# Four graph layers on one core: the order of ScalarE's and VectorE's work, the store's queue and the bias matmuls

## The chip, the cores and the metric

One core of a Trainium2 chip runs the kernel. The metric is the device time of one execution in microseconds. Three executions were timed. Four layers of a graph network are applied in turn to 16 graphs of 512 nodes with 128 features each; all graphs and all four layers are in the one launch.

## The reference

```python
x = layernorm(x + L0(x, adj))      # attention over rows
x = layernorm(x + L1(x, adj))      # attention over columns, elu
x = layernorm(x + L2(x, adj))      # attention over rows, elu, with a bias
x = layernorm(x + L3(x, adj))      # sum over neighbours per relation

# L0, L2:  h = x W (+ b);  e[i,j] = leaky_relu(h_i.a1 + h_j.a2)
#          alpha = softmax_j(where(adj, e, -1e9));  out = alpha h   (L2: elu)
# L1:      the same with softmax over i
# L3:      sum over r in 1..4 of ((adj == r) x) W_r + bias
```

Shapes: x is 16 x 512 x 128 float32 and adj is 16 x 512 x 512 int32 that holds only 0 and 1, so of the four relations only the first has entries. The kernel checks that on the way and has a second path (`redo`) for other inputs, which does not run here.

## The kernel before

A work item is one graph in one layer; item number n is 16 times the layer plus the graph, so items 0 to 15 are layer 0, 16 to 31 layer 1 (softmax over columns), 32 to 47 layer 2 and 48 to 63 layer 3 (the relation layer). Every engine has one instruction stream, written out by a Python loop over slots. In slot n an engine does its share for several items at once: `at(k)` is item n + k. So in slot n of the attention layers TensorE attends for item n, projects item n + 3 and transposes item n + 4. Nothing plans the order: an engine works through its stream as written and waits for counting semaphores, so the order of the calls inside a slot function is the order on the engine.

The steps that the change and the prediction touch, by their names:

- TensorE, attention slot: `next_transpose` (line 413, x of item n + 4), `spread_max` (line 456), `spread_rows` (line 473), `project` (lines 429 to 438, item n + 3), `attend` (line 486). In layer 2 `project_layer` begins with two matmuls in bf16 over 65 rows that put the bias into PSUM (lines 429 and 431): `rank_one` holds ones, `bias2_parts` holds three bf16 parts of the bias in rows 0, 32 and 64, twice for two chunks and once more times 512 for the mean of h. The float32 projections then add to it.
- ScalarE, attention slot: `elu` (item n - 1), `node_factors` (item n + 2, its first instruction is line 634 and waits for the maximum that VectorE reduced at line 866), `take_next` (copies h of item n + 3, lines 628 and 630, and xT of item n + 4, line 619, out of PSUM), and `take_norm` (line 690, four instructions that write the normalized X; item n - 3 in layers 0 and 2, item n - 2 in layer 1). A flag `near_column_layer` puts `take_next` ahead of `take_norm` in the slots in which item n + 1 or item n - 2 is of layer 1, and behind it in the others.
- VectorE, attention slot: `own_max` (line 861, waits for the copied h of item n + 3), `add_elu` (line 977), `finish` (line 983, the statistics), `aggregate` (line 990).
- GpSimd: `elu_low` (line 283), `mean` (line 234), `find_rstd` and `find_offset` (lines 265, 268, 273, 277), after which `take_norm` can run.
- Relation slot: ScalarE makes the middle bf16 part of x for item n + 3 (line 752), the high part for item n + 4 (line 759), copies the gathered sums of item n + 1 (line 766) and normalizes item n - 2 (line 690). VectorE makes the low part for item n + 3 (line 1049) and the rest for item n + 4 (line 1057), and then for item n - 1 the sum y (`take_out`, line 969), the statistics and their aggregate (lines 983, 990). `take_out` also waits until the normalization of the item two before has read the shared buffer of y. TensorE gathers for item n + 1 (line 518) and projects item n (line 531). SyncE stores each finished graph to HBM (line 193) when its normalization is done.

The relation slots begin while the attention slots of layer 2 still run; for slots 44 to 50 one slot holds both.

Of the kernel before, what the change touches and what calls it, by code (L numbers as in the profile page):

```python
# [6 lines left out]
BF16 = mybir.dt.bfloat16  # L7
# [5 lines left out]
P = 128  # L13
G = 16
N = 512
# [30 lines left out]
def build(nc, x, adj, adj_rows, w_in, w_out, a_in, b2, ab2, w3, b3, out):  # L46
    ctx = ExitStack()
    with ctx:
# [66 lines left out]
        bias2_hi = sb("bias2_hi", [P, 130], BF16)  # L115
        bias2_mid = sb("bias2_mid", [P, 130], BF16)
        bias2_rest = sb("bias2_rest", [P, 130])
        bias2_parts = sb("bias2_parts", [P, 260 + D], BF16)
        bias2_low = sb("bias2_low", [P, 130], BF16)
        rank_one = sb("rank_one", [P, P], BF16)  # L120
        bias2_col = sb("bias2_col", [P, 1])
        bias3 = sb("bias3", [P, D])
        ab2_sb = sb("ab2_sb", [P, 2])
# [52 lines left out]
        @block.sync  # L176
        def _(sp):

            def load_x(it):
                sp.dma_start(X[:, it.g, :, :], x[it.g, :, :, :]).then_inc(sem(f"x_in{it.g}"), 16)  # L180

            for n in range(G):
                if n >= 4:

                    sp.wait_ge(sem(f"mask_in{n - 3}"), 16)
                load_x(item(n))
            sp.dma_start(w_rel[:, :, :], w3.rearrange("r d o -> d r o")).then_inc(sem("w_late"), 16)
            sp.dma_start(bias3[:, :], b3.partition_broadcast(P)).then_inc(sem("w_late"), 16)

            for n in range(G * LAYERS, G * (LAYERS + 1)):  # L190
                it = item(n)
                sp.wait_ge(sem("x_new"), it.done)
                sp.dma_start(out[it.g, :, :, :], X[:, it.g, :, :]).then_inc(sem("out"), 16)
            sp.wait_ge(sem("out"), 16 * G)

            with sp.If(not_binary(sp)):
                with sp.Fori(0, G) as g:
                    settle(sp)

                    sp.wait_ge(sem("re_adj_free"), g + 1)  # L200
                    sp.dma_start(adj_in[:, :, :], adj[g, :, :, :]).then_inc(sem("re_in"), 16)
                    sp.dma_start(X[:, g, :, :], x[g, :, :, :]).then_inc(sem("re_in"), 16)
                    sp.wait_ge(sem("re_x"), g * (LAYERS + 1) + (LAYERS + 1))
                    sp.dma_start(out[g, :, :, :], X[:, g, :, :]).then_inc(sem("re_out"), 16)
                sp.wait_ge(sem("re_out"), 16 * G)
# [195 lines left out]
        def _(pe):  # L401
# [22 lines left out]
                transpose_x(X[:, it.g, :, :]).then_inc(sem("xT_ps"), 1)  # L424

            def project_layer(l, b):

                if l == 2:
                    pe.matmul(h_ps[:, 0, 0:260], rank_one[0:65, :], bias2_parts[0:65, 0:260],
                              start=True, stop=False)  # L430
                    pe.matmul(h_ps[:, 1, 0:260 + D], rank_one[0:65, :], bias2_parts[0:65, :],
                              start=True, stop=False)
                for c in range(C):
                    last = pe.matmul(h_chunk_ps(c, 130), xT[:, b, c * P:(c + 1) * P], wx[:, l, :],  # L434
                                     start=(l != 2), stop=(l != 2 or c == 1))
                if l in (0, 2):

                    last = pe.matmul(h_mean_ps, x_sum[:, b:b + 1].broadcast_to([P, P]), wx[:, l, 0:D],
                                     start=(l != 2), stop=True)
                return last  # L440

            def project(it):
# [156 lines left out]
        def _(act):  # L599
# [113 lines left out]
            def attention_slot(at, n):  # L713
                if at(1) and at(1).l == 1:
                    take_rows(at(1))
                if at(-1) and at(-1).l == 1:
                    elu(at(-1))
                if at(2) and at(2).l in (0, 2):
                    node_factors(at(2))
                if at(-1) and at(-1).l == 2:  # L720
                    elu(at(-1))
                near_column_layer = any(at(k) and at(k).l == 1 for k in (1, -2))
                if near_column_layer:
                    take_next(at)
                if at(-3) and at(-3).l != 1:
                    take_norm(at(-3))
                if at(-2) and at(-2).l == 1:
                    take_norm(at(-2))
                if not near_column_layer:
                    take_next(at)  # L730
                if at(2) and at(2).l == 1:
                    column_hinge(at(2))
                if n == G + 10:

                    act.wait_ge(sem("bias2"), 5)
                    for row, part in ((0, bias2_hi), (32, bias2_mid), (64, bias2_low)):
                        rows = slice(row, row + 1)
                        act.copy(bias2_parts[rows, 0:130], part[rows, :])
                        act.copy(bias2_parts[rows, 130:260], part[rows, :])
                        last = act.activation(bias2_parts[rows, 260:260 + D], part[rows, 0:D], ACT.Copy, scale=float(N))  # L740
                    last.then_inc(sem("bias2_parts"), 1)
                if n == -1:
                    act.wait_ge(sem("b2_ps"), 1)
                    act.copy(b2_a[:, :], o_ps[1][:, 0, 0:2]).then_inc(sem("b2_a"), 1)
                if at(0) and at(0).l == 0:
                    flag(at(0))

            def relation_slot(at, n):
                if at(3):
                    it = at(3)  # L750
                    act.wait_ge(sem("split_rest"), it.of_layer)
                    act.copy(split[:, it.r, 1, :, :], rest[:, it.b, :, :]).then_inc(sem("split_mid"), 1)  # L752
                if at(4):
                    it = at(4)
                    act.wait_ge(sem("x_new"), it.done - G)
                    if it.g >= 4:

                        act.wait_ge(sem("sums"), it.of_layer - 4)
                    act.copy(split[:, it.r, 0, :, :], X[:, it.g, :, :]).then_inc(sem("split_hi"), 1)
                if at(1):  # L760
                    it = at(1)
                    act.wait_ge(sem("sums"), it.of_layer)
                    if it.g >= 2:

                        act.wait_ge(sem("att"), it.done - 2)
                    act.copy(xT[:, it.b, :], sums_ps[it.b][:]).then_inc(sem("sum_taken"), 1)
                if at(-2):
                    it = at(-2)
                    take_norm(it)

            def redo():
                with act.Fori(0, G) as g:
# [75 lines left out]
        def _(dve):  # L848
            dve.memset(minus_half[:], -0.5)
            dve.memset(ones_bf[:], 1.0).then_inc(sem("ready"), 1)  # L850
            dve.memset(bias2_parts[:], 0.0)
            dve.memset(rank_one[:, :], 1.0)
            dve.memset(floor_col[:], FLOOR)
            for f, value in enumerate((1 - SLOPE, SLOPE - 1, -SLOPE, 1 - SLOPE, SLOPE)):
                dve.memset(shift_k[:, f:f + 1], value)
# [146 lines left out]
            def attention_slot(at, n):  # L1002
# [38 lines left out]
                if at(-1) and at(-1).l == 1:  # L1041
                    add_elu(at(-1))
                    finish(at(-1))
                    aggregate(at(-1))
            def relation_slot(at, n):
                if at(3):
                    it = at(3)
                    dve.wait_ge(sem("split_mid"), it.of_layer)
# [8 lines left out]
                    dve.tensor_tensor(rest[:, it.b, :, :], X[:, it.g, :, :], split[:, it.r, 0, :, :], ALU.subtract)\  # L1057
                        .then_inc(sem("split_rest"), 1)
                if at(-1):
                    take_out(at(-1))  # L1060
                    finish(at(-1))
                    aggregate(at(-1))
                if n == FLAG_SLOT:

# [164 lines left out]
```

## Time and profile before

| | |
|---|---|
| median of 3 executions | 442.65 us (441.46 to 443.04) |
| the profiled execution's own time | 442.65 us |
| its span, first to last instruction | 440.8 us |
| TensorE matmul busy | 366.6 us, 83% |
| VectorE busy | 368.5 us, 84% |
| ScalarE busy | 316.0 us, 72% |
| GpSimd busy | 294.1 us, 67% |
| mean granted clock of TensorE | 0.952 of full speed |

The span is 1.85 us shorter than the execution's time; what lies around the span is taken as fixed. No engine is busy for the whole span, and the shares are means over four layers with different limits, so the trace is read by stretches. Rows of the timeline give the start in us, the duration, the engine, the line, the operation and the names written and read; a number in brackets is how long the engine sat idle before, with the work that released it.

### The profile page before, as it was taken

The page shows a single profiled execution, that of the slowest core. Times are in us where ns is not written, and L with a number is a line of the kernel's source. Part 1 is how long each engine was busy: PE and PEld are TensorE (multiplying, and loading weights), DVE is VectorE, ACT ScalarE, POOL GpSimd, SP SyncE. Part 2 cuts the span into 40 slices and gives each one's busy share as a digit, 9 for nine tenths or more (in the row PEclk, how much of TensorE's full clock was granted, in tenths as well). Part 3 has the DMA queues.
Part 4 walks back from the last instruction along what each step waited for, and adds up shares of the span by engine and source line. Part 5 has one row for each costly group of instructions (what it writes and reads, how often), then busy time and mean ns, then how long its engine had stood idle before and what let it go on. Part 6 is the DMA issues. An engine that isn't in the chain of part 4 may idle for free. (4 is left out here: it accounts for less than half of the span.)

```text
span 440.8 us, 9222 instructions
## 1 busy us (share of the span) xinstructions
PE 366.6 (83%) x2770; PEld 326.6 (74%) x2777; DVE 368.5 (84%) x1406; ACT 316.0 (72%) x814; POOL 294.1 (67%) x430
## 2 busy tenths in 40 slices
PE   2689999999977776976787799899999789898860
PEld 1689999999877776876787799889888674454540
DVE  0067999999999999999999988889898987887862
ACT  2378999999855865655755867778787667877853
POOL 3226889977656644545463676888788867788782
PEclk9999999999988989898898999999999999999995
DMA  6999664000000000000000000000000000012122
GB/s 159 220 248 250 142 127 78 0 2 1 3 1 2 0 1 1 1 1 2 1 1 1 1 1 2 0 2 2 0 1 4 0 1 1 25 72 74 67 77 75
DMA packets 8756, 18.19 MB, mean 41 GB/s; under 512 B 1280, under 2 KB 2560, under 8 KB 8704
## 3 DMA queue, kind: packets, MB, share of 16 engines
q0 software_dynamic: 2304, 8.39, 10.0%
q1 hardware_dynamic: 5280, 8.72, 5.6%
q10 hardware_dynamic: 1120, 0.46, 0.5%
q8 instruction: 24, 0.39, 0.4%
q14 instruction: 28, 0.23, 0.2%
HBM read 21.76 MB, written 4.19 MB: 59 GB/s over the span
## 5 line engine op out<-in xcount | busy, mean ns | idle before, releaser
L486 PE MATMUL o_ps<-h_scaled,PT 128*128 128x129 f32 (+1 forms) x1536 | 190.3, 285 | 2.5 <-DVE PT L911 1.2
L486 PEld LDWEIGHTS o_ps<-h_scaled,PT 128*128 128x128 f32 x1536 | 186.2, 202 | 3.5 <-issue 1.7
L690 ACT ACTIVATE X<-y,offset,rstd 128x128 f32<-128x128 f32 x256 | 105.0, 481 | 47.9 <-POOL offset L277 47.9
L911 DVE SCALAR_TENSOR_TENSOR PT<-rows_ps,factors,MT 128x512 f32<-128x512 f32 x128 | 88.8, 737 | 0.6 <-PE rows_ps L473 0.2
L434 PE MATMUL h_ps<-wx,xT 128*128 128x130 f32 x384 | 58.8, 301 | 24.8 <-DVE smax L866 24.1
L434 PEld LDWEIGHTS h_ps<-wx,xT 128*128 128x128 f32 x384 | 52.5, 208 | 31.7 <-issue 31.5
L268 POOL TENSOR_TENSOR rstd<-var_eps,neg_half 128x4 f32<-128x4 f32 x64 | 68.9, 1077 | 5.0
L983 DVE BATCH_NORM_STATS2 stats<-y 128x6 f32<-128x128 f32 x256 | 56.0, 281 | 6.7 <-DVE y L963 0.5
L283 POOL TENSOR_TENSOR elu_exp<-elu_exp,X 128x512 f32<-128x512 f32 x32 | 40.8, 1274 | 15.0 <-ACT elu_exp L684 14.7
L258 POOL TENSOR_TENSOR h_scaled<-hx,factors 128x516 f32<-128x516 f32 x32 | 33.7, 1052 | 19.9 <-ACT factors L650 10.2
L906 DVE SCALAR_TENSOR_TENSOR PT<-MT,empty_col,edge 128x512 f32<-128x512 bf16 x64 | 44.3, 744 | 0.0
L258 POOL TENSOR_TENSOR h_scaled<-hx,col_tmp 128x512 f32<-128x512 f32 x16 | 16.7, 1046 | 40.9 <-DVE col_tmp L931 40.9
L889 DVE SCALAR_TENSOR_TENSOR edge<-q_rows,col_tmp,rows_ps 128x512 f32<-128x512 f32 x64 | 43.1, 736 | 0.2 <-ACT rows_ps L664 0.2
L234 POOL TENSOR_TENSOR mean_term<-h_mean,empty_row 128x512 f32<-128x512 f32 x32 | 38.3, 1196 | 7.4 <-DVE residual L963 7.3
L413 PE MATMUL xT_ps<-ident,X 128*128 128x128 f32 x192 | 31.1, 287 | 8.6 <-ACT xT L619 8.1
L265 POOL TENSOR_TENSOR var_eps<-mean_var,eps_tile 128x4 f32<-128x4 f32 x64 | 14.8, 231 | 26.2 <-DVE mean_var L990 25.7
L703 ACT ACTIVATE square_out<-MT,minus_half 128x2048 bf16<-128x2048 bf16 x16 | 32.0, 1999 | 0.0
L630 ACT COPY hx<-h_ps 128x520 f32<-128x520 f32 x48 | 27.8, 579 | 5.5 <-PE h_ps L434 5.3
L413 PEld LDWEIGHTS xT_ps<-ident,X 128*128 128x128 f32 x192 | 22.5, 145 | 11.6 <-ACT xT L619 10.9
L619 ACT ACTIVATE xT<-xT_ps 128x512 f32<-128x512 f32 x48 | 28.8, 601 | 1.3 <-PE xT_ps L413 1.3
L990 DVE BATCH_NORM_AGGREGATE mean_var<-stats 128x2 f32<-128x6 f32 x256 | 24.2, 156 | 3.7
L684 ACT ACTIVATE elu_exp<-elu_low_arg 128x512 f32<-128x512 f32 x32 | 20.2, 631 | 8.0 <-DVE y L977 5.8
(104 smaller groups left out, 596.0 us busy)
## 6 DMA issues: line engine op xcount, KB each, us to landing
MT<-adj_by_j POOLq DMA_DIRECT2D x16, 512.0 KB, 8.8
X<-x SPq DMA_DIRECT2D x16, 256.0 KB, 6.5
out<-X SPq DMA_DIRECT2D x16, 256.0 KB, 2.0
w_rel<-w SPq DMA_DIRECT2D x1, 256.0 KB, 5.1
w_back<-w_by_output ACTq DMA_DIRECT2D x1, 192.0 KB, 3.3
wx<-w_by_input ACTq DMA_DIRECT2D x1, 192.0 KB, 5.5
bias<-b ACTq DMA_DIRECT2D x1, 64.0 KB, 4.6
bias<-b SPq DMA_DIRECT2D x1, 64.0 KB, 5.8
```

Source lines behind the costliest of these rows:

```text
L234: pool.tensor_tensor(mean_term[:, it.b, :, :], h_mean[:, it.m, :].unsqueeze(1).broadcast_to([P, C, D]), empty_row[:, it.g, :].unsqueeze(2) ...
L258: pool.tensor_tensor(h_scaled[:, it.b, :, first:1 + D], hx[:, it.r, :, first:1 + D], by.unsqueeze(2).broadcast_to([P, C, 1 + D - first]), ...
L268: pool.tensor_tensor(rstd[:, it.b, :], var_eps[:, it.b, :], neg_half[:], ALU.pow)\
L283: pool.tensor_tensor(elu_exp[:, :, :], elu_exp[:, :, :], X[:, it.g, :, :], ALU.add)\
L413: last = pe.transpose(xT_ps[:, c * P:(c + 1) * P], rows[:, c, :], ident[:])
L434: last = pe.matmul(h_chunk_ps(c, 130), xT[:, b, c * P:(c + 1) * P], wx[:, l, :], start=(l != 2), stop=(l != 2 or c == 1))
L486: last = pe.matmul(o_ps[it.b][:, ic, first:1 + D], PT[:, it.b, jc, ic * P:(ic + 1) * P], h_scaled[:, it.b, jc, first:1 + D], start=(jc == ...
L690: last = act.activation(X[:, g, c, :], y[:, b, c, :], ACT.Identity, bias=offset[:, b, c:c + 1], scale=rstd[:, b, c:c + 1])
L889: dve.scalar_tensor_tensor(out=edge[:, c, :], in0=q_rows[:, :], scalar=col_tmp[:, it.b, WEIGHT, c:c + 1], in1=rows_ps[:], op0=ALU.mult, op ...
L906: dve.scalar_tensor_tensor(out=PT[:, it.b, c, :], in0=m, scalar=empty_col[:, it.g, c:c + 1], in1=edge[:, c, :], op0=ALU.max, op1=ALU.min, ...
L911: dve.scalar_tensor_tensor(out=PT[:, it.b, c, :], in0=rows_ps[:], scalar=factors[:, it.b, 1, c:c + 1], in1=m, op0=ALU.max, op1=ALU.mult, * ...
L983: last = dve.bn_stats(stats[:, c, :], y[:, b, c, :])
```

## The change

Five edits:

1. The bias of layer 2 is added by a bf16 matmul behind each float32 projection (130 columns, four times) and one behind the matmul for the mean (128 columns, with a second plane of `rank_one` that holds 512), in place of the two wide ones ahead of them.
2. `bias2_parts` therefore needs 130 columns: three small copies on ScalarE in place of nine.
3. The flag that puts `take_next` ahead of `take_norm` on ScalarE now looks only at item n + 1. That differs from before in slots 31, 32 and 33.
4. The stores are issued by ScalarE, each behind its normalization, and no longer by SyncE. ScalarE waits for its own semaphore of the normalization first.
5. In the relation slots VectorE does `take_out` and the statistics of item n - 1 ahead of the two split steps; the aggregate stays behind them.

```diff
-                if l == 2:
-                    pe.matmul(h_ps[:, 0, 0:260], rank_one[0:65, :], bias2_parts[0:65, 0:260],
-                              start=True, stop=False)
-                    pe.matmul(h_ps[:, 1, 0:260 + D], rank_one[0:65, :], bias2_parts[0:65, :],
-                              start=True, stop=False)
                 for c in range(C):
                     last = pe.matmul(h_chunk_ps(c, 130), xT[:, b, c * P:(c + 1) * P], wx[:, l, :],
-                                     start=(l != 2), stop=(l != 2 or c == 1))
+                                     start=True, stop=(l != 2))
+                    if l == 2:
+                        last = pe.matmul(h_chunk_ps(c, 130), rank_one[0:65, 0, :], bias2_parts[0:65, :],
+                                         start=False, stop=True)
                 if l in (0, 2):
                     last = pe.matmul(h_mean_ps, x_sum[:, b:b + 1].broadcast_to([P, P]), wx[:, l, 0:D],
-                                     start=(l != 2), stop=True)
+                                     start=True, stop=(l != 2))
+                    if l == 2:
+                        last = pe.matmul(h_mean_ps, rank_one[0:65, 1, :], bias2_parts[0:65, 0:D],
+                                         start=False, stop=True)
...
-                near_column_layer = any(at(k) and at(k).l == 1 for k in (1, -2))
-                if near_column_layer:
+                in_column_layer = at(1) and at(1).l == 1
+                if in_column_layer:
                     take_next(at)
                 if at(-3) and at(-3).l != 1:
                     take_norm(at(-3))
                 if at(-2) and at(-2).l == 1:
                     take_norm(at(-2))
-                if not near_column_layer:
+                if not in_column_layer:
                     take_next(at)
...
-                    for row, part in ((0, bias2_hi), (32, bias2_mid), (64, bias2_low)):
-                        rows = slice(row, row + 1)
-                        act.copy(bias2_parts[rows, 0:130], part[rows, :])
-                        act.copy(bias2_parts[rows, 130:260], part[rows, :])
-                        last = act.activation(bias2_parts[rows, 260:260 + D], part[rows, 0:D], ACT.Copy, scale=float(N))
-                    last.then_inc(sem("bias2_parts"), 1)
+                    act.copy(bias2_parts[0:1, :], bias2_hi[0:1, :])
+                    act.copy(bias2_parts[32:33, :], bias2_mid[32:33, :])
+                    act.copy(bias2_parts[64:65, :], bias2_low[64:65, :]).then_inc(sem("bias2_parts"), 1)
...
-            for n in range(G * LAYERS, G * (LAYERS + 1)):
-                it = item(n)
-                sp.wait_ge(sem("x_new"), it.done)
-                sp.dma_start(out[it.g, :, :, :], X[:, it.g, :, :]).then_inc(sem("out"), 16)
-            sp.wait_ge(sem("out"), 16 * G)
...
                     take_norm(it)
+                    act.wait_ge(sem("x_new"), it.done)
+                    act.dma_start(out[it.g, :, :, :], X[:, it.g, :, :]).then_inc(sem("out"), 16)
...
             def relation_slot(at, n):
+                if at(-1):
+                    take_out(at(-1))
+                    finish(at(-1))
                 if at(3):
...
                 if at(-1):
-                    take_out(at(-1))
-                    finish(at(-1))
                     aggregate(at(-1))
```

## Rows read from the trace of the kernel before

**Rows 1.** Chain that ended last: start, us, engine, tile, line, one relation slot.

```profile
390.64 0.68 DVE rest L1057
...
393.00 0.39 DVE mean_var L990 x4
...
393.74 1.43 POOL rstd L268
```

**Rows 2.** Timeline, ScalarE and weight loads in two relation slots.

```profile
391.42 1.65 ACT L690 ACTIVATE X<-y,offset,rstd 128x128 f32<-128x128 f32 x4 [0.42 <-POOL offset L277]
...
392.04 0.97 PEld L531 LDWEIGHTS o_ps<-w_rel,xT 128*128 128x128 f32 x8 [1.05 <-issue]
...
392.97 0.60 ACT L752 CAST split<-rest 128x512 bf16<-128x512 f32 x1
...
395.62 0.97 PEld L531 LDWEIGHTS o_ps<-w_rel,xT 128*128 128x128 f32 x8 [0.32 <-issue]
...
395.72 1.65 ACT L690 ACTIVATE X<-y,offset,rstd 128x128 f32<-128x128 f32 x4 [1.15 <-POOL offset L277]
```

**Rows 3.** Timeline, the relation stage's start and end.

```profile
372.08 1.65 ACT L690 ACTIVATE X<-y,offset,rstd 128x128 f32<-128x128 f32 x4 [1.02 <-POOL offset L277]
...
415.49 0.68 DVE L969 TENSOR_TENSOR y<-o_ps,residual 128x512 f32<-128x512 f32 x1
...
430.93 0.69 DVE L969 TENSOR_TENSOR y<-o_ps,residual 128x512 f32<-128x512 f32 x1 [0.84 <-issue]
...
434.99 1.65 ACT L690 ACTIVATE X<-y,offset,rstd 128x128 f32<-128x128 f32 x4 [1.34 <-POOL offset L277]
```

**Rows 4.** The stores' issues, ns min/median/max.

```profile
L193 SPq DMA_DIRECT2D out<-X x16: 340/340/347, 381.6 to 436.7; - x16
```

**Rows 5.** Timeline of the start: one issue of a load on ScalarE.

```profile
1.69 0.62 ACTq L603 DMA_DIRECT2D wx<-w_by_input  x1
```

**Rows 6.** Timeline, slots 31 to 34, where layer 2 begins.

```profile
255.19 0.15 DVE L861 TENSOR_REDUCE smax_own<-hx 128x1 f32<-128x4 f32 x1
...
256.61 1.65 ACT L690 ACTIVATE X<-y,offset,rstd 128x128 f32<-128x128 f32 x4 [2.17 <-POOL offset L277]
...
259.54 1.27 POOL L283 TENSOR_TENSOR elu_exp<-elu_exp,X 128x512 f32<-128x512 f32 x1 [0.83 <-ACT elu_exp L684]
...
263.62 1.65 ACT L690 ACTIVATE X<-y,offset,rstd 128x128 f32<-128x128 f32 x4 [1.59 <-POOL offset L277]
...
267.92 1.27 POOL L283 TENSOR_TENSOR elu_exp<-elu_exp,X 128x512 f32<-128x512 f32 x1 [0.61 <-ACT elu_exp L684]
...
271.00 1.65 ACT L690 ACTIVATE X<-y,offset,rstd 128x128 f32<-128x128 f32 x4 [1.92 <-POOL offset L277]
...
272.56 0.28 ACT L634 ACTIVATE shifts<-shift_k,smax 128x3 f32<-128x3 f32 x1
```

**Rows 7.** Timeline, one steady slot of layer 2.

```profile
300.50 1.63 ACT L690 ACTIVATE X<-y,offset,rstd 128x128 f32<-128x128 f32 x4
...
302.20 0.57 ACT L630 COPY hx<-h_ps 128x520 f32<-128x520 f32 x1
...
302.67 0.59 ACT L619 ACTIVATE xT<-xT_ps 128x512 f32<-128x512 f32 x1
...
303.40 0.42 PEld L413 LDWEIGHTS xT_ps<-ident,X 128*128 128x128 f32 x4 [0.48 <-ACT xT L619]
...
304.54 0.30 ACT L634 ACTIVATE shifts<-shift_k,smax 128x3 f32<-128x3 f32 x1 [1.18 <-DVE smax L866]
...
307.15 1.64 ACT L690 ACTIVATE X<-y,offset,rstd 128x128 f32<-128x128 f32 x4
```

**Rows 8.** Timeline, the bias matmuls and the projection behind them.

```profile
304.65 0.27 PE L429 MATMUL h_ps<-bias_parts,rank_one 65*128 65x260 bf16 x1
...
304.92 1.06 PE L434 MATMUL h_ps<-wx,xT 128*128 128x130 f32 x8
```

**Rows 9.** Timeline, one of the nine bias copies, slot 26.

```profile
217.36 0.29 ACT L739 COPY bias_parts<-bias_low 1x130 bf16<-1x130 bf16 x1
```

More of the change, by code:

```diff
@@ L117, in build @@
         bias2_rest = sb("bias2_rest", [P, 130])
-        bias2_parts = sb("bias2_parts", [P, 260 + D], BF16)
+        bias2_parts = sb("bias2_parts", [P, 130], BF16)
         bias2_low = sb("bias2_low", [P, 130], BF16)
-        rank_one = sb("rank_one", [P, P], BF16)
+        rank_one = sb("rank_one", [P, 2, P], BF16)
         bias2_col = sb("bias2_col", [P, 1])
@@ L188, in _ @@
             sp.dma_start(bias3[:, :], b3.partition_broadcast(P)).then_inc(sem("w_late"), 16)
-            for n in range(G * LAYERS, G * (LAYERS + 1)):
-                it = item(n)
-                sp.wait_ge(sem("x_new"), it.done)
-                sp.dma_start(out[it.g, :, :, :], X[:, it.g, :, :]).then_inc(sem("out"), 16)
-            sp.wait_ge(sem("out"), 16 * G)
             with sp.If(not_binary(sp)):
+                sp.wait_ge(sem("out"), 16 * G)
                 with sp.Fori(0, G) as g:
@@ L851, in _ @@
             dve.memset(bias2_parts[:], 0.0)
-            dve.memset(rank_one[:, :], 1.0)
+            dve.memset(rank_one[:, 0, :], 1.0)
+            dve.memset(rank_one[:, 1, :], float(N))
             dve.memset(floor_col[:], FLOOR)
```

## The prediction

> **What bounds the kernel now.** I read the chain that ended last first, then the timeline of the two stages that the edits touch, then the waits around the moved instructions.
>
> In the relation stage the chain goes round once in two slots [rows 1]: on VectorE the split step, the rest, y, the statistics and their aggregate; on GpSimd rstd; on ScalarE the four normalizations; then ScalarE's middle part of the split, for which VectorE's next split step waits. Normalizations of one parity start 7.88 us apart (two slots: 3.58 and 4.30 [rows 2]), so a slot costs 3.94. TensorE's eight projection weight loads start 3.58 us apart in the slot in which it doesn't wait [rows 2], which is its own floor.
>
> In steady layer 2 a slot costs 6.65 us (normalization to normalization [rows 7]), and the chain is ScalarE's whole slot plus the short way from the copy of xT through TensorE's transposes and VectorE's maximum back to ScalarE's first factor instruction: xT to that instruction is 1.87 us, from there to the normalization 2.61, from there to xT 2.17 [rows 7]. TensorE has 0.48 us to spare there [rows 7]. Slots 31 to 33 are different: ScalarE has done `take_next` early and then sits idle for the offset of item n - 2, 2.17, 1.59 and 1.92 us [rows 6].
>
> **Edit 3, the flag (costs time).** In slots 31 to 33 `take_next` now stands behind the normalization that waits for GpSimd. Behind the waiting instruction are then the copy of h, which VectorE's `own_max` needs, and the copy of xT, which TensorE's transposes of the next slot need. From the normalization's start to the start of the h copy is 1.70 us, its 0.57 makes 2.27 to its end, and xT starts at 2.17 [rows 7].
>
> - Slot 31. GpSimd's work ahead of offset 29 hangs on nothing that moved, so the normalization stays at 256.61 [rows 6]. h is there at 258.9, and VectorE, which did `own_max` at 255.19 [rows 6], does it at 258.95: 3.8 late, idle meanwhile.
> - Slot 32. VectorE's y of item 30 follows (0.7), then ScalarE's exponent that waits for it (0.63), so `elu_low` starts at about 260.6 instead of 259.54. The normalization came 4.08 behind it (259.54 to 263.62 [rows 6]): 264.7. h is there at 267.0.
> - Slot 33. VectorE does `own_max`, y, statistics and aggregate (2.2, since rest, y, statistics and aggregate together are 2.75 in [rows 1]), then the maximum: the factor instructions start at 269.85. The exponent is done 2.7 later (the 2.61 of [rows 7] and its own tail), `elu_low` starts at 272.6, and the normalization 3.08 behind it, as 267.92 to 271.00 [rows 6]: 275.7. xT starts at 277.85.
> - Slot 34. The factor instructions start 1.87 later, at 279.7. Before it was 272.56 [rows 6].
>
> From there both streams are the same and go by the same chain, so the whole 7.2 us stays. Lower bound: only the first stall counts, the later ones having been covered, 3.8. Upper bound: the added idle time lets TensorE's clock fall in these slots; its 0.42 us of transposes in the chain [rows 7] would double three times, 8.4. I take 7.2, for I can follow each step.
>
> **Edit 5, y first (gains time).** Without the split steps ahead of it, y of item k waits for another thing: the normalization of item k - 2, which reads the same buffer. The end of the kernel shows that loop bare: y of item 63 starts at 430.93, right behind the end of the normalization of item 61, and its own normalization starts at 434.99 and ends 1.65 later [rows 3]. That is 5.71 + 0.09 = 5.80 us for two slots. With the split step and the rest between statistics and aggregate (1.3, twice the 0.68 of [rows 1] less the overlap) it is 7.1, 3.55 a slot. ScalarE's middle part now runs beside y and the statistics and is off the chain. In that loop rstd is as in the tail; if it stays as long as the 1.43 of [rows 1], it is 3.75.
>
> So three things come close together: this loop 3.55, TensorE 3.58, and ScalarE, which takes edit 4.
>
> **Edit 4, the stores on ScalarE (costs part of it back).** Now ScalarE needs from the normalization's start to the middle part's 1.55 us (391.42 to 392.97), and from there to the next possible normalization 1.60 (392.97 to 395.72 less 1.15 idle) [rows 2], 3.15 together. With the store it must see the last normalization end (1.65 instead of 1.55 and some 0.06 for the semaphore) and issue: SyncE's issue of the same store is 0.34 us [rows 4], a load's on ScalarE 0.62 [rows 5]. With 0.34 and a gap of 0.04: 1.60 + 1.65 + 0.06 + 0.38 = 3.69. With 0.62: 3.97. Queued behind the issue are the next split parts and the copy of the sums for TensorE. I take 0.34, the row for the same transfer: 3.69, and ScalarE is the bound by a little. SyncE has nothing else to do there, so taking the issue from it gains nothing.
>
> The Trainium skill (DMA: Bandwidth & Descriptors, the section on the anatomy of one DMA) puts the issuing sequencer's dispatch at about 50 ns. The rows here do not bear that out for the time the queue is taken, 0.34 at least; by that rule ScalarE would need 3.40 and TensorE's 3.58 would be the pace.
>
> The sum for edits 4 and 5. y of item 48 can start when the normalization of item 46 ends: 372.08 + 1.65 = 373.8 [rows 3]. y of item 58 is ten slots later: 373.8 + 36.9 = 410.7, against 415.49 [rows 3]. Gain 4.8 us. From there to the end the split steps run out, the tail is the bare loop before and after, and the issue hides in ScalarE's 1.34 us of idle time ahead of each normalization [rows 3]; the last store leaves ScalarE as soon as it left SyncE. Bounds: 5.9 at TensorE's 3.58 (409.6), 2.0 at 3.97 (413.5).
>
> **Edit 1, the bias matmuls.** The two old ones take 0.27 us of TensorE's stream (304.65 to 304.92 [rows 8]) for 648 columns, so 0.054 for 130 columns. A float32 pass of 130 columns is spaced 0.13 (1.06 for eight [rows 8]), with its own weight load. Five new ones cost between 0.27 and 0.65: 0 to 0.38 more an item. I take the middle, 0.2, and charge nothing, since the 0.48 us for which TensorE waits for xT covers it [rows 7]. Without the cover the worst is 0.38 for some 11 steady slots, 4 us.
>
> **Edit 2, six copies fewer** on ScalarE in slot 26, 0.2 apart and 0.29 long each [rows 9]. VectorE's chain sets the pace in layer 1, so I charge 0; at most 1.4 us gained. The changed constants at the start lie beside the load of the weights.
>
> **Sum.** The profiled execution took 442.65 us, which is also the median of the three. 442.65 + 7.2 - 4.8 = 445.05. I predict 445.1.
>
> **The rivals.**
>
> A. *The relation stage runs at TensorE's pace*, 3.58, the issue being cheaper than any row shows. 442.65 + 7.2 - 5.9 = 443.95. For it: TensorE does reach 3.58 in every second slot. Against: 0.34 on SyncE in all 16 stores.
>
> B. *The issue costs ScalarE as much as a load's did*, 0.62. 442.65 + 7.2 - 2.0 = 447.9. For it: it is a row of that engine. Against: that load was cut into shorter pieces than the store.
>
> C. *The bias matmuls reach the path.* TensorE's cover of 0.48 is a single wait, and VectorE's row sums follow the attention's end closely. 445.1 + 4 = 449.
>
> D. *The moved copies are mostly hidden* (the other side). Only the stall of slot 31 stays, 3.8 us, because in slots 32 and 33 VectorE and ScalarE had idle time anyway: 442.65 + 3.8 - 4.8 = 441.7. If even that were made up ahead of the relation stage, 437.9, faster. It decides for "not slower" when the reorder costs under 4.8. Against: VectorE is in order and `own_max` stands ahead of everything it could do meanwhile; and the chain from slot 34 on has no slack to give back.
>
> **How the numbers follow.** Forecast 0.52 (its own range 443.3 to 447.2, of it 0.40 slower and 0.12 within the bound), A 0.10, B 0.10, C 0.08, D with 3.8 us 0.12 (0.09 within, 0.03 faster), D with nothing 0.08. Changes under 0.5% (2.2 us: 440.4 to 444.9) are what a measurement can't tell from none. Slower 0.40 + 0.10 + 0.08 = 0.58; within 0.12 + 0.10 + 0.09 = 0.31; faster 0.03 + 0.08 = 0.11. The range reaches from D's 441.7 to C's 449 with a little at each end: 440.5 to 449.3.
>
> **What would show it.** In the profile after: in slots 31 to 33 VectorE's `own_max` is idle for the h copy, some 3.8, 2.5 and 4.3 us, and from there layer 2 is 7 us later at the same 6.65 us a slot. In the relation stage y starts right behind a normalization's end, every 3.7 us; ScalarE has hardly an idle gap, and an issue of 0.34 us stands between its normalization and its middle part. Wrong: no waits of `own_max` on the copy (D), a slot of 3.9 us or more there (B), a layer 2 slot above 6.65 us (C).

## The result, and the profile after

The changed kernel takes 454.45 us (median of 4 runs, 452.15 to 457.47) against 442.85 for the kernel before in the same session (4 runs, 441.46 to 444.64): 1.0268 times as long, 95% interval 1.0220 to 1.0318. That is +11.6 us where +2.4 was forecast. It is slower, as forecast, but the time lies outside the range. The profiled execution took 452.63 us, 9.98 more than the one of before. Kernels below in which nothing ahead of slot 30 was changed reach it at anything from 244.75 to 248.41 us in their profiles; so the account goes by stages behind it, and its sum is that of the two profiles, not of the medians.

Of the page of the kernel after, the head and the busy shares (us, share of the span, instructions):

```profile
span 450.8 us, 9312 instructions
PE 374.0 (83%) x2818; PEld 332.3 (74%) x2825; DVE 372.5 (83%) x1407; ACT 316.2 (70%) x808; POOL 294.6 (65%) x430
```

TensorE's 7.4 us more than before are the five short bias matmuls per item (with edits 1 and 2 alone it is busy 374.0 us as well); VectorE's 4.0 more are the first hint of what the forecast lacked, since no VectorE instruction was added beyond one memset. The 10 us are found by stage. One instruction marks the stages in both kernels, ScalarE's copy of xT (one row per slot, slots 30, 36 and 43 here; start in us, duration). Kernel before:

```profile
246.57 0.61 ACT L619 ACTIVATE xT<-xT_ps 128x512 f32<-128x512 f32 x1
...
289.36 0.59 ACT L619 ACTIVATE xT<-xT_ps 128x512 f32<-128x512 f32 x1
...
335.94 0.59 ACT L619 ACTIVATE xT<-xT_ps 128x512 f32<-128x512 f32 x1
```

With the last normalization at 434.99 [rows 3], before has 42.79 us from slot 30 to 36, 46.58 to slot 43 and 99.05 to the last normalization. Kernel after, the same rows, slots 31 to 34 between them, one relation slot, and the last normalization (in brackets the idle time before and its releaser):

```profile
246.03 0.61 ACT L614 ACTIVATE xT<-xT_ps 128x512 f32<-128x512 f32 x1
...
255.72 1.65 ACT L685 ACTIVATE X<-y,offset,rstd 128x128 f32<-128x128 f32 x4 [3.41 <-POOL offset L272]
...
258.04 0.16 DVE L856 TENSOR_REDUCE smax_own<-hx 128x1 f32<-128x4 f32 x1 [3.64 <-ACT hx L625]
...
263.96 1.65 ACT L685 ACTIVATE X<-y,offset,rstd 128x128 f32<-128x128 f32 x4 [2.03 <-POOL offset L272]
...
266.27 0.16 DVE L856 TENSOR_REDUCE smax_own<-hx 128x1 f32<-128x4 f32 x1 [2.61 <-ACT hx L625]
...
277.14 0.16 DVE L856 TENSOR_REDUCE smax_own<-hx 128x1 f32<-128x4 f32 x1 [4.29 <-ACT hx L625]
...
278.94 0.30 ACT L629 ACTIVATE shifts<-shift_k,smax 128x3 f32<-128x3 f32 x1 [1.24 <-DVE smax L861]
...
286.76 0.30 ACT L629 ACTIVATE shifts<-shift_k,smax 128x3 f32<-128x3 f32 x1 [3.15 <-DVE smax L861]
...
298.20 0.59 ACT L614 ACTIVATE xT<-xT_ps 128x512 f32<-128x512 f32 x1
...
344.80 0.59 ACT L614 ACTIVATE xT<-xT_ps 128x512 f32<-128x512 f32 x1
...
400.66 0.20 POOL L272 TENSOR_TENSOR offset<-neg_mean,rstd 128x4 f32<-128x4 f32 x1
...
400.77 0.68 DVE L1047 TENSOR_TENSOR split<-rest,split 128x512 bf16<-128x512 f32 x1
400.81 1.77 POOL L325 TENSOR_TENSOR residual<-X,bias 128x512 f32<-128x512 f32 x1
401.04 1.65 ACT L685 ACTIVATE X<-y,offset,rstd 128x128 f32<-128x128 f32 x4
...
401.36 1.76 DVE L1055 TENSOR_TENSOR rest<-X,split 128x512 f32<-128x512 f32 x1
...
402.72 0.35 ACTq L763 DMA_DIRECT2D out<-X  x1
...
403.16 0.62 ACT L744 CAST split<-rest 128x512 bf16<-128x512 f32 x1 [0.47 <-DVE rest L1055]
...
445.20 1.65 ACT L685 ACTIVATE X<-y,offset,rstd 128x128 f32<-128x128 f32 x4 [1.34 <-POOL offset L272]
```

| stage | before | after | difference | forecast |
|---|---|---|---|---|
| xT of slot 30 to xT of slot 36 | 42.79 | 52.17 | +9.38 | +7.2 (edit 3) |
| to xT of slot 43 | 46.58 | 46.60 | +0.02 | 0 (edit 1) |
| to the last normalization | 99.05 | 100.40 | +1.35 | -4.8 (edits 4, 5) |

What lies ahead of slot 30 (-0.54, well inside the spread named above) and behind the last normalization (-0.23) makes up the 9.98 of the two profiles. So there are two misses: 2.2 us in the first stage and 6.15 in the relation stage.

The relation slot shows the second. `rest` takes 1.76 us where it took 0.68 [rows 1], beside GpSimd's `residual` of 1.77; ScalarE's middle part then waits 0.47 for it. In the kernel before, the residual waited for y and took 1.27, beside the statistics of y, which read one input:

```profile
391.24 0.68 DVE L969 TENSOR_TENSOR y<-o_ps,residual 128x512 f32<-128x512 f32 x1
...
392.00 1.27 POOL L330 TENSOR_TENSOR residual<-X,bias 128x512 f32<-128x512 f32 x1 [0.62 <-DVE y L969]
```

The groups of VectorE's instructions of the stretch 376 to 421 us (count, busy us, mean ns of one) show the same over many slots. Kernel before:

```profile
L1049 DVE TENSOR_TENSOR split<-rest,split 128x512 bf16<-128x512 f32 x11 | 7.6, 692 | 6.2 <-ACT split L752 6.2
L1057 DVE TENSOR_TENSOR rest<-X,split 128x512 f32<-128x512 f32 x10 | 6.8, 684 | 0.0
```

Kernel after:

```profile
L1055 DVE TENSOR_TENSOR rest<-X,split 128x512 f32<-128x512 f32 x10 | 11.1, 1114 | 0.0
L1047 DVE TENSOR_TENSOR split<-rest,split 128x512 bf16<-128x512 f32 x10 | 7.8, 779 | 1.1 <-ACT split L744 1.1
```

### The profile page after: what moved, and what is told of

It is laid out like the page before. It is cut to its first block and busy times, and to the rows that moved or that the text cites. A ratio compares the mean times of both kernels' runs of the same rounds, so it can differ in the third digit from the quotient of the medians.

```text
span 450.8 us, 9312 instructions
## 1 busy us (share of the span) xinstructions
PE 374.0 (83%) x2818; PEld 332.3 (74%) x2825; DVE 372.5 (83%) x1407; ACT 316.2 (70%) x808; POOL 294.6 (65%) x430
## 5 line engine op out<-in xcount | busy, mean ns | idle before, releaser
L423 PE MATMUL h_ps<-wx,xT 128*128 128x130 f32 x384 | 65.2, 308 | 29.1 <-DVE smax L861 27.9
L423 PEld LDWEIGHTS h_ps<-wx,xT 128*128 128x128 f32 x384 | 54.9, 205 | 40.0 <-issue 38.7
L263 POOL TENSOR_TENSOR rstd<-var_eps,neg_half 128x4 f32<-128x4 f32 x64 | 66.4, 1038 | 5.0
L856 DVE TENSOR_REDUCE smax_own<-hx 128x1 f32<-128x4 f32 x48 | 7.3, 152 | 27.2 <-ACT hx L625 27.2
L629 ACT ACTIVATE shifts<-shift_k,smax 128x3 f32<-128x3 f32 x32 | 9.4, 294 | 26.3 <-DVE smax L861 26.3
```

What stands on the lines that cost most here:

```text
L263: pool.tensor_tensor(rstd[:, it.b, :], var_eps[:, it.b, :], neg_half[:], ALU.pow)\
```

## The experiments

"Stage" below is the time in the profile between the marks of the table. Times with an interval were measured against the kernel before on the same chip in the same session. Stage lengths come from one profile of each kernel; where nothing was changed they agree with the kernel before to 0.15 us, but for the relation stage of the kernel with TensorE kept busy, which is 0.42 shorter.

### One part of the change at a time

**The flag alone (edit 3).**

```diff
-    near_column_layer = any(at(k) and at(k).l == 1 for k in (1, -2))
+    near_column_layer = bool(at(1) and at(1).l == 1)
```

> The kernel before with edit 3 alone (the flag; slots 31 to 33). Theory S (the normalization's wait now holds back the copy of h, and TensorE's clock falls for one slot behind the stalls): VectorE's own_max waits some 3.6, 2.6 and 4.3 us for the copy, TensorE's granted clock falls in slot 34, +8 to +9 us in all, about 451. Rival 1 (the clock plays no part; what came on top of the prediction's 7.2 us is edit 1's bias matmuls): +7.2, about 450. Rival 2 (mostly hidden): +4 or less.

Measured: 452.23 against 444.63, ratio 1.0196 (1.0120 to 1.0272); first stage +9.63, relation stage 0. So edit 3 is the larger part of the loss, and it costs 2.2 to 2.4 us more than its 7.2.

**The bias matmuls and copies alone (edits 1 and 2).** The edit is theirs in the diff.

> The kernel before with edits 1 and 2 alone (a bias matmul behind each projection, three copies in place of nine). Theory: an item's projection takes some 0.3 us longer, covered in the steady slots of layer 2 and paid in slots 31 to 33, where TensorE has no idle time (+1); six copies fewer in slot 26 let the next hinge come in time (-0.9). Sum 0, within 1.5 us of 442.7. Rival: the matmuls reach the path in every slot, +4.

Measured: 443.34, ratio 0.9979 (0.9944 to 1.0014), no change. The time from slot 30 to 43 is 88.99 against 89.37.

**The stores on ScalarE alone (edit 4).** The edit is its part of the diff, VectorE's order as before.

> The kernel before with edit 4 alone (stores issued by ScalarE behind each normalization). Theory: in the old order ScalarE's middle part is on the chain right behind the normalization, so the issue of 0.35 us and the wait for the normalization's end lengthen the loop of two slots by about 0.45 us: 8.3 in place of 7.88, over some 10 slots +2.5 us, about 445. Rival: the issue is free (queued beside the engine's work), 0.

Measured: 448.34, ratio 1.0104 (1.0035 to 1.0172); the relation stage is 2.71 longer. Timeline of that kernel, two slots:

```profile
392.60 1.65 ACT L685 ACTIVATE X<-y,offset,rstd 128x128 f32<-128x128 f32 x4
...
394.27 0.35 ACTq L766 DMA_DIRECT2D out<-X  x1
...
394.67 0.62 ACT L747 CAST split<-rest 128x512 bf16<-128x512 f32 x1 [0.42 <-ACT X L685]
...
401.02 1.26 ACT L685 ACTIVATE X<-y,offset,rstd 128x128 f32<-128x128 f32 x3
```

From the normalization to the middle part it is 2.07 us where it was 1.55 [rows 2]; two slots are 8.42 against 7.88. In the old order that stretch lies in the chain, so the issue costs its full price.

**y first alone (edit 5, the stores on SyncE).**

```diff
 def relation_slot(at, n):
+    if at(-1):
+        take_out(at(-1))
+        finish(at(-1))
     if at(3):
...
     if at(-1):
-        take_out(at(-1))
-        finish(at(-1))
         aggregate(at(-1))
```

> The kernel before with edit 5 alone (y and its statistics ahead of the split steps), stores on SyncE. Theory P (GpSimd's residual add now lies on top of VectorE's split and rest, which have two SBUF inputs; the one that comes second waits for the whole of the other): split or rest of 1.7 us in place of 0.68 in one slot of two, residual of 1.7 in place of 1.27; the stage stays near 3.9 us a slot, 441 to 443. Rival Q (the prediction's loop; edit 4 spoiled it): 3.6 us a slot, -4 to -5, about 438.

Measured: 445.70, ratio 1.0038 (0.9995 to 1.0081); relation stage +1.17. Its timeline:

```profile
390.26 1.65 ACT L690 ACTIVATE X<-y,offset,rstd 128x128 f32<-128x128 f32 x4 [0.87 <-POOL offset L277]
...
393.61 1.77 POOL L330 TENSOR_TENSOR residual<-X,bias 128x512 f32<-128x512 f32 x1
...
394.17 1.76 DVE L1060 TENSOR_TENSOR rest<-X,split 128x512 f32<-128x512 f32 x1
...
398.46 0.88 ACT L690 ACTIVATE X<-y,offset,rstd 128x128 f32<-128x128 f32 x2 [0.87 <-POOL offset L277]
```

Two slots are 8.20 us, the same as with the stores on ScalarE (397.45 to 405.65 in the kernel after). So edit 5 makes 1.17 of the +1.35 of the kernel after, the rest is no more than two profiles differ by, and in that order the store's 0.35 does not lengthen the slots. The theory of the two engines named the place; its slot and its total were too low.

**The change without edit 3.** The flag of before in the kernel after.

> The changed kernel with edit 3 alone undone (take_next again ahead of take_norm in slots 31 to 33). Sum theory (edit 3 costs 9 us, edit 5 with 4 costs 1.2, edits 1 and 2 nothing): +1 us, about 444 on a chip where before is 442.7. Rival (edits interact, the bias matmuls cost in slots 31 to 33 once these are tight again): +3.

Measured: 446.20 against 442.53, ratio 1.0102 (1.0042 to 1.0161). Its first stage is 42.87, the relation stage +1.35. In the profiles the parts add up. The timed ratio is larger than that of y first alone (1.0038), but the two intervals overlap, so the timed runs don't decide whether the store costs something on top.

### GpSimd's residual and VectorE's split

**y first, residual left out.** GpSimd's addition of the bias in layer 3 is left out, and y adds X instead (in this kernel, the next one, and the one marked so below, the bias of layer 3 is missing).

```diff
-    pool.tensor_tensor(residual[:, it.b, :, :], X[:, it.g, :, :],
-                       bias3[:, :].unsqueeze(1).broadcast_to([P, C, D]),
-                       ALU.add).then_inc(sem("residual"), 1)
...
-    dve.tensor_tensor(y[:, it.b, :, :], o[:, :, 1:1 + D], residual[:, it.b, :, :],
+    dve.tensor_tensor(y[:, it.b, :, :], o[:, :, 1:1 + D], X[:, it.g, :, :],
```

> Edit 5 alone, with GpSimd's residual add of layer 3 left out (VectorE adds X itself; the bias of layer 3 is missing). Theory P (VectorE's rest waits for GpSimd's residual, which holds what both need): rest is 0.68 us in every slot, two slots come down from 8.20 to about 7.2 (TensorE's 3.58 each), the stage is 5 us or more shorter than with edit 5 alone. Rival R (the new order is itself the cost, through TensorE's late copy of the sums or the wait for the normalization): two slots stay above 8 us.

Measured: 437.49 against 443.25, ratio 0.9886 (0.9815 to 0.9957); relation stage -5.7. Its timeline:

```profile
390.97 1.65 ACT L686 ACTIVATE X<-y,offset,rstd 128x128 f32<-128x128 f32 x4 [0.89 <-POOL offset L277]
...
394.88 0.69 DVE L1056 TENSOR_TENSOR rest<-X,split 128x512 f32<-128x512 f32 x1
...
398.17 1.26 ACT L686 ACTIVATE X<-y,offset,rstd 128x128 f32<-128x128 f32 x3 [0.94 <-POOL offset L277]
```

`rest` is 0.69 again, and two slots are 7.20: the 7.1 of the forecast.

**The old order, residual left out** (the control).

> The kernel before, its order unchanged, with the same residual add left out (control). Theory P: nothing on the chain collides with the residual there, it lies beside y's statistics, so two slots stay at 7.9 us. If it falls to 7.2 here too, the residual was in the way in any order and e5 says nothing on the collision.

Measured: 442.02, ratio 0.9981 (0.9937 to 1.0025); two slots 7.87, as with the residual; the stage is 1.54 shorter in the profile, all of it from 399 us on, and the timed runs show no change. So in the old order the residual doesn't set the pace.

**y, statistics and aggregate all ahead of the split** (stores on SyncE).

```diff
 def relation_slot(at, n):
+    if at(-1):
+        take_out(at(-1))
+        finish(at(-1))
+        aggregate(at(-1))
     if at(3):
...
-    if at(-1):
-        take_out(at(-1))
-        finish(at(-1))
-        aggregate(at(-1))
```

> The kernel before with y, statistics and aggregate all ahead of the split steps (edit 5 with the aggregate moved along), stores on SyncE. Theory P: the residual now starts right behind y and lies beside statistics and aggregate (one input each), so split and rest stay 0.68; the loop is 6.2 to 6.8 for two slots and TensorE's 3.58 becomes the pace: 7.2 for two slots, -4 us, about 439 to 440. Rival: the collision comes back in another place (rstd of 1.4 us, or split held up), two slots of 7.8 or more, no gain.

Measured: 440.17 against 443.25, ratio 0.9934 (0.9899 to 0.9969), faster than both kernels; stage -2.75. Its timeline:

```profile
390.50 1.65 ACT L690 ACTIVATE X<-y,offset,rstd 128x128 f32<-128x128 f32 x4
...
394.05 1.27 POOL L330 TENSOR_TENSOR residual<-X,bias 128x512 f32<-128x512 f32 x1
...
394.26 1.65 ACT L690 ACTIVATE X<-y,offset,rstd 128x128 f32<-128x128 f32 x4
...
394.68 1.19 DVE L1053 TENSOR_TENSOR split<-rest,split 128x512 bf16<-128x512 f32 x1
...
395.28 0.65 POOL L265 TENSOR_TENSOR var_eps<-mean_var,eps_tile 128x4 f32<-128x4 f32 x1
```

One slot is 3.76. GpSimd no longer waits for the aggregate behind a stretched `rest`; now `split` stands in the residual's shadow (1.19), and `var_eps`, 0.20 in the kernel after, takes 0.65 beside `split`.

**The same, with GpSimd's residual behind rstd and offset.** On GpSimd the two blocks change places.

> y, statistics and aggregate ahead of the split steps on VectorE (as in the run of that name) and, on GpSimd, the residual add behind rstd and offset. Theory P (the collision of residual with split was what kept a slot at 3.77 us): split is 0.68 us again, a slot is 3.58 to 3.65 us, another -1.5 us: -4.5 against before. Rival: rstd collides instead (1.4 us and more) and a slot stays at 3.77.

Measured: 440.46 against 442.53, ratio 0.9949 (0.9916 to 0.9983). The slot stays 3.76 and `split` 1.19: GpSimd works almost without a gap (28.2 of 30 us busy from 384 to 414, in this kernel and in the one above), and the residual comes at the same place of the round. VectorE is 28.4 us busy there. Which of the two sets the pace in these orders is not shown.

**All aggregation first, residual left out** (bias of layer 3 missing).

> The version with y, the statistics and the aggregate ahead of the split, with the residual of layer 3 left out (so the bias of layer 3 is not added). Theory C (GpSimd against VectorE): the split falls from 1.19 to near 0.69 and the slot from 3.77 to TensorE's pace, 3.5 to 3.65; the stage from slot 43's transposes to the last normalization takes 1.5 to 3 us less than with the residual, 93.5 to 95 us. Theory T (TensorE or ScalarE already sets 3.77): the split falls too, but the slot stays at 3.74 to 3.78 and the stage at 96 us.

Measured once: 435.50 against 443.80; stage 90.42, 5.9 less than with the residual. Its timeline:

```profile
391.07 1.08 PEld L527 LDWEIGHTS o_ps<-w_rel,xT 128*128 128x128 f32 x8
...
394.25 0.66 DVE L1049 TENSOR_TENSOR split<-rest,split 128x512 bf16<-128x512 f32 x1
...
398.04 1.08 PEld L527 LDWEIGHTS o_ps<-w_rel,xT 128*128 128x128 f32 x8
```

`split` is 0.66, and TensorE's weight loads of two slots are 6.97 apart, 3.49 a slot. TensorE is busy 39.88 of 40 us from 378 to 418. So the 3.76 was the residual's doing, and TensorE's floor is a little below the 3.58 of [rows 2]. How much of it was the collision and how much the residual's own time on GpSimd, this kernel can't tell apart, as it leaves out both. The gain is about twice the 1.5 to 3 us that the theory expected.

### Where the other 2.2 us of edit 3 come from

**The flag alone, with TensorE kept busy.** 14 spare transposes in slot 32 and 28 in slot 34, ahead of the real ones.

```diff
+    if n in (32, 34):
+        pe.wait_ge(sem("PT"), (n + 1) * C)
+        for _ in range(14 if n == 32 else 28):
+            pe.transpose(rows_ps[:, 0:P], ident[:], ident[:])
```

> Edit 3 alone as before, with 14 transposes of a constant on TensorE ahead of slot 32's work and 28 ahead of slot 34's, where it sits idle for 2.0 and 3.9 us (their output is overwritten). Theory C (the clock falls behind the long idle time of slot 34 and TensorE's projection and attention then reach the path): granted clock stays at full speed in slot 34, xT of the next slot comes 1.5 us sooner, edit 3 costs 7.5 to 8 us. Rival (the clock has no part in it): 9.5 us as with edit 3 alone.

Measured: 452.85 against 442.53, ratio 1.0239 (1.0180 to 1.0298), not less than with the flag alone. In the profile the first stage is +8.58, 1.05 below the flag alone. The first factor instruction of slot 34 is 7.39 us late, as with the flag alone (7.38), and from there to slot 36 it is 1.19 us longer than before, where the flag alone has 2.25. The projection of slot 34 takes its full-clock 1.06, but the clock is low in slot 32 instead (0.57 from 260 to 264 us, 1.00 there with the flag alone). So one profile puts about 1 us of the extra on the clock in slot 34 and leaves 1.2, and the timed runs resolve neither.

**The flag moved in slot 31 alone.** By the edit, `take_next` goes behind `take_norm` in that slot; what the next two texts call a notification set behind the copy is this move.

```diff
-    near_column_layer = any(at(k) and at(k).l == 1 for k in (1, -2))
+    near_column_layer = any(at(k) and at(k).l == 1 for k in (1, -2)) and n not in (31,)
```

> The notification is set behind the copy in slot 31 alone, the other slots as before. Theory A (each moved wait adds its own delay): own_max of slot 31 starts 3.8 us late, the stage from slot 30's transposes to slot 36's grows by 2.5 to 4 us over 42.8. Theory B (what later slots have in reserve takes it back): it grows by under 1.5 us, since VectorE's later own_max instructions have a margin on the hx copies.

Measured once: 446.89 against 443.80; first stage +4.46. Relative to slot 30, the first factor instruction of slot 34 is 4.45 late, and from there to slot 36 it is 16.81 us, as before (289.36 less 272.56 [rows 6], 16.80).

**In slot 33 alone.** The same with 33.

> The notification is set behind the copy in slot 33 alone. Theory A: the stage from slot 30's transposes to slot 36's grows by 3 to 5 us, and TensorE's granted clock falls below 0.8 in its idle stretch behind it, with the costs of the slots moved one by one adding up to the 9.6 of all three. Theory B: it grows by under 1.5 us here and in the run with slot 31 alone, and only the waits together cost 9.6.

Measured once: 448.75; first stage +5.63. The factor instruction of slot 34 is 3.07 late, and from there to slot 36 it is 19.36, 2.56 more. Here the extra lies. The windows of that run (busy us of PE, PEld, DVE, ACT, POOL, then TensorE's granted clock) and its timeline:

```profile
272.00:276.00 4.00, 1.62 (x8) 1.62 (x9) 0.48 (x4) 2.33 (x7) 0.42 (x1) 0.60 0.00 0
276.00:280.00 4.00, 4.00 (x21) 3.87 (x20) 3.81 (x13) 3.26 (x11) 2.56 (x2) 0.54 0.01 4
```

```profile
274.38 1.12 PE L413 MATMUL xT_ps<-ident,X 128*128 128x128 f32 x4 [4.12 <-ACT xT L619]
...
276.07 0.30 ACT L634 ACTIVATE shifts<-shift_k,smax 128x3 f32<-128x3 f32 x1 [1.75 <-DVE smax L866]
...
276.89 1.94 PE L434 MATMUL h_ps<-wx,xT 128*128 128x130 f32 x8
...
279.05 4.02 PE L486 MATMUL o_ps<-h_scaled,PT 128*128 128x129 f32 x32
...
283.99 0.30 ACT L634 ACTIVATE shifts<-shift_k,smax 128x3 f32<-128x3 f32 x1 [3.34 <-DVE smax L866]
```

The same slot in the kernel before:

```profile
269.64 0.60 PE L413 MATMUL xT_ps<-ident,X 128*128 128x128 f32 x4
...
272.21 3.74 PE L486 MATMUL o_ps<-h_scaled,PT 128*128 128x129 f32 x32
...
276.51 0.66 PE L413 MATMUL xT_ps<-ident,X 128*128 128x128 f32 x4 [0.56 <-ACT xT L619]
```

Before, TensorE began this slot's transposes 2.92 us ahead of the factor instruction at 272.56, and needed 2.57 from them to the attention. Now it begins 1.69 ahead, since it too sat idle (4.12) for the late xT, and needs 4.67, since the granted clock after that idle time is near the lower of its two levels (0.54 of full speed, where 1.2 GHz would be 0.50; the transposes take 1.12 instead of 0.60, the projection 1.94 instead of 1.06 [rows 8]). So the attention is 2.10 + 1.23 = 3.33 later beside ScalarE's stream, TensorE's reserve of 0.56 takes part of it, ScalarE waits 3.34 in slot 35, and 2.56 reach slot 36. Both parts come from one wait, that of xT in slot 33, and both are in these rows.

The two single moves make 4.46 + 5.63 = 10.1, all three together 9.63. That leaves nothing for the wait of slot 32, which was not moved alone. Theory A holds, with both of its numbers too low.

### A step further in layer 2

**`take_next` ahead of `take_norm` through all of layer 2.**

```diff
-    near_column_layer = any(at(k) and at(k).l == 1 for k in (1, -2))
+    near_column_layer = any(at(k) and at(k).l >= 1 for k in (1, -2))
```

> The kernel before with take_next ahead of take_norm through all of layer 2 (the flag widened where edit 3 narrowed it). Theory: the normalization's 1.6 us leaves the chain that sets 6.65 us a slot, and TensorE's 6.15 becomes the pace: some nine slots times 0.5, -4 us. Rival: another wait takes its place at once (the normalization later, y's buffer late on VectorE), 6.6 us a slot and no gain.

Measured: 443.39 against 443.25, ratio 1.0001 (0.9967 to 1.0035). A slot is 6.53 instead of 6.65. By the marks above, the time up to slot 43 is 2.4 us shorter and the next stage 1.54 longer, but this edit moves the mark itself: the copy of xT now stands ahead of the normalization in its slot, and the step from slot 34 to 35 alone is 1.55 shorter. By the first factor instructions, whose place is unchanged, the gain is 0.12 a slot and 0.84 up to slot 43, and it is still 0.84 at the last normalization. So nothing takes it back; it is too small for the timed runs to show. The theory's 0.5 a slot did not come.

**Both together**: this one with all aggregation first and GpSimd's changed order.

> As the run before, and take_next ahead of take_norm through layer 2. If the two gains add: -4.5 and -1.3, about -5.8 us (-1.3%). If not: as the run before.

Measured: 440.22 against 442.53, ratio 0.9942 (0.9911 to 0.9973). It beats both kernels. In the timed runs it is no better than the same kernel without this edit (0.9949); from slot 30 to the last normalization its profile is 0.73 us shorter.

## Why the prediction was wrong

**Edit 3, up to slot 34: right.** The kernel after is 0.88 us ahead of the traced one when it comes to slot 31. Less that, the forecast's times were 255.73, 263.8 and 274.8 for the three normalizations, 258.07 for the first `own_max` and 278.8 for the factor instruction of slot 34; the rows above have 255.72, 263.96, 274.83, 258.04 and 278.94. The waits of `own_max`, forecast as 3.8, 2.5 and 4.3, are 3.64, 2.61 and 4.29. From slot 30's xT the instruction is 6.92 late here, and 7.38 with the flag alone.

**"From there both streams are the same and go by the same chain, so the whole 7.2 us stays": the first step that failed.** It was true of ScalarE and false of TensorE. Before, TensorE began slot 34's transposes 2.92 us ahead of the factor instruction; here it is 1.19 (277.75 to 278.94), and behind them it ran at a lower clock (0.78 from 280 to 284 us). The stage took 9.38 us longer. The forecast's upper bound of 8.4 (7.2 and three times 0.42 are 8.46) counted the clock on the transposes alone, but the projection behind them ran at that clock as well, and the lost lead was in no bound.

**Edit 5: the step that cost most.** "With the split step and the rest ... (1.3, twice the 0.68 of [rows 1] less the overlap) it is 7.1." The 0.68 was measured in an order in which GpSimd's residual waits for y, whose input it overwrites, and so starts beside the statistics. In the new order y is long done; the residual starts as soon as GpSimd is through with the offset (400.66), and that is beside the split step. The split step, the residual and the rest then end as if they ran one after the other: `split` ends at 401.45, the residual 1.13 later at 402.58, and `rest` 0.54 after that at 403.12, though it started at 401.36. Two slots became 8.20 instead of 7.10, and a forecast gain of 4.8 became a loss of 1.35. Without the residual the loop came out at 7.20, so the loop was read rightly, and its term for the split step and the rest, 1.3, was mis-sized: 2.35 from the start of one to the end of the other (400.77 to 403.12), because of a neighbour.

The Trainium skill (SBUF — State Buffer, the section on who interferes with whom) says: "A DVE instruction with two SBUF inputs contends with a GpSimd instruction that reads SBUF". The trace agrees: `rest` and `split` read two SBUF tiles and grow from 0.68 to 1.76 and 1.19; y reads one from PSUM and stays at 0.67 beside GpSimd's rstd (396.47, with all aggregation first). A row that fits this stood ahead of the forecast: rstd took 1.43 there [rows 1], beginning beside VectorE's split step, and 1.02 in every second slot and in layer 2. That this was the same collision was not tested alone. The forecast carried it along as a number ("if it stays as long as the 1.43") and did not ask what made it long.

**Edit 4: its price was right, its place was not.** The issue takes 0.35 (forecast 0.34 from [rows 4]); with the wait for the normalization's end the middle part starts 2.07 us after the normalization's start, where the forecast had 2.09. Its 0.06 for the semaphore came from no row; from the normalization's end to the issue it is 0.03 (399.10 to 399.13). But ScalarE was not the bound of the new order, so the store cost nothing there that the slots show, and 2.7 us in the old order. Whether ScalarE's 3.69 would have been the bound without the collision was not run: the loop of 7.20 has its stores on SyncE. The 50 ns of dispatch that the forecast cited from the Trainium skill (DMA: Bandwidth & Descriptors, Anatomy of one DMA) stand there in the account of a DMA that GpSimd issues; these rows have 0.35 for ScalarE's issue.

**Edits 1 and 2: rightly charged with nothing, the price an item too low.** From the projection's first weight load to the attention's, the new form takes 1.68 us (in slot 33 of the kernel after) against 1.31, so 0.37 more an item, the upper end of the forecast's 0 to 0.38 and not its middle; the cover held, and the slot stayed at 6.65.

**The rivals.** D (moved copies hidden) fell with the three waits of `own_max`; B (0.62 for an issue) fell with 0.35; C (bias matmuls on the path) with the slot of 6.65; and TensorE's pace (A) was not reached with the residual in place. None of them held a collision of two engines that the new order puts side by side, and the range was built from the rivals, so it ended at 449.3. That the change was forecast as slower, and rightly, rests on edit 3: for edits 4 and 5 together the forecast had a gain of 4.8 where the profile has a loss of 1.35.

## What to carry to other kernels

A duration from a trace holds for the neighbours that it had. When an edit moves an instruction of VectorE with two SBUF inputs, list what GpSimd will be doing at its new time; where one instruction takes 0.68 in one slot and more in another, or a small GpSimd instruction varies between 1.02 and 1.43, look for such a pair colliding already. And when a wait is put into a pipeline, follow every engine behind it, not only the one that waits: part of the lead that TensorE had over ScalarE was spent, and in the run of slot 33 that took 1.2 us beside the clock's 2.1.

## What the runs showed of the hardware

- VectorE and GpSimd behaved as if they took turns for whole instructions: `split` and `rest`, 1.28 us from the first's start to the second's end with the residual left out (394.29 to 395.57 with y first), took 2.35 us with the residual between them. Even GpSimd's instructions on 128 x 4 elements were stretched beside VectorE's `split` and `rest`: with all aggregation first `var_eps` took 0.65 in place of 0.20 and rstd 1.34 in place of 1.02, and with the residual left out still 0.56 and 1.33.
- The issue of one 256 KB store held ScalarE's queue for 0.35 us, and with the wait on its own normalization left the engine idle for 0.42.
- After 4.12 us without work TensorE's transposes and projection ran at about half speed (granted clock 0.60, then 0.54), though ScalarE and GpSimd had worked meanwhile. With the flag alone they came back after 3.91 us at full speed (0.65), and the clock fell behind them (0.71 from 276 to 280 us). Filling the gap in slot 34 with spare transposes brought the full clock back there and the low clock appeared in slot 32. The kernel before has such a stretch too: 0.58 from 252 to 256 us, with TensorE busy throughout.
